# The returns of the routed rows: one choice scaled by ScalarE and added by TensorE in the PSUM bank

**Profile.** One profiled execution on the slowest core, in us unless ns is written; L12 is line 12 of the kernel. 1 busy time (PEld: TensorE's weight loads), 2 busy tenths in 40 slices (PEclk: granted clock), 3 DMA queues, 4 the chain that ended last, 5 costly groups with the idle time before them and its releaser, 6 DMA issues. The chain is left out here.

```text
span 2969.9 us, 52727 instructions
## 1 busy us (share of the span) xinstructions
PE 2411.7 (81%) x18555; PEld 2015.9 (68%) x18555; DVE 1550.9 (52%) x3135; ACT 1163.6 (39%) x2271; POOL 501.8 (17%) x812
## 2 busy tenths in 40 slices
PE   6989599869987849868968999999999999964266
PEld 4868489759965734658867777777777777744254
DVE  4636612232235751144637777777777777733455
ACT  3333222112213321123315666666666666614442
POOL 0000022112212110420001222222222222110043
PEclk9999799879988959978989999999999999977577
DMA  5000033134323120322773421433253452030243
GB/s 139 1 1 1 20 92 95 56 94 136 110 78 80 57 92 35 103 94 70 279 255 117 115 70 37 120 104 109 79 149 112 120 148 66 19 84 17 75 134 119
DMA packets 136392, 273.54 MB, mean 92 GB/s; under 512 B 33666, under 2 KB 70568, under 8 KB 133060
## 3 DMA queue, kind: packets, MB, share of 16 engines
q1 hardware_dynamic: 117332, 217.49, 23.4%
q0 software_dynamic: 18800, 52.69, 6.6%
HBM read 466.52 MB, written 65.74 MB: 179 GB/s over the span
## 5 line engine op out<-in xcount | busy, mean ns | idle before, releaser
L2669 PE MATMUL tx_ring<-g_ident,tx_p 128*128 128x128 f32 x2552 | 399.6, 283 | 42.8 <-DVE tx_p_t L2914 9.1
L2669 PEld LDWEIGHTS tx_ring<-g_ident,tx_p 128*128 128x128 f32 x2552 | 287.5, 142 | 148.5 <-DVE tx_p_t L2914 36.4
L2914 DVE COPY tx_p_t<-tx_ring 128x512 f32<-128x512 f32 x464 | 306.7, 687 | 147.9 <-PE tx_ring L2669 144.9
L2907 DVE TENSOR_REDUCE tx_neg_max<-tx_scores 128x1 f32<-128x1354 f32 x232 | 361.4, 1558 | 16.5 <-PE tx_scores L2657 16.5
L2803 ACT ACTIVATE tx_p<-tx_scores,tx_neg_max 128x1354 f32<-128x1354 f32 x232 | 322.4, 1390 | 104.6 <-DVE tx_neg_max L2907 103.5
L2657 PE MATMUL tx_scores<-tx_keys,tx_queries 96*128 96x512 f32 (+1 forms) x696 | 202.2, 399 | 14.1 <-DMA tx_queries<-tx_q_hi 11.2
L2810 ACT ACTIVATE tx_p_t<-tx_ring 128x384 f32<-128x384 f32 x232 | 113.2, 488 | 237.1 <-PE tx_ring L2669 233.6
L2709 PE MATMUL tx_ring<-tx_p_t,tx_values 128*32 128x128 f32 x5104 | 151.3, 274 | 16.5 <-ACT tx_p_t L2810 16.4
L2709 PEld LDWEIGHTS tx_ring<-tx_p_t,tx_values 128*32 128x32 f32 x5104 | 135.8, 110 | 27.6 <-ACT tx_p_t L2810 27.6
L3046 POOL TENSOR_SCALAR tx_std<-tx_mean_var 128x1 f32<-128x1 f32 x58 | 14.8, 254 | 768.3 <-DVE tx_mean_var L2978 401.4
L192 PE MATMUL ln_turned<-g_ident,g_xn 128*128 128x128 f32 x176 | 40.3, 415 | 118.1 <-DVE g_xn L179 118.1
(11 more groups left out here) (962 smaller groups left out, 5218.9 us busy)
## 6 DMA issues: line engine op xcount, KB each, us to landing
tx_keys<-expert_keys SPq DMA_DIRECT2D x696, 169.5 KB
lv1e_w<-in_L_ffn_W SPq DMA_DIRECT2D x232, 256.0 KB
tx_w<-in_L_ffn_W SPq DMA_DIRECT2D x58, 1024.0 KB
lv0e_w<-in_L_ffn_W SPq DMA_DIRECT2D x200, 256.0 KB
tx_values<-expert_values SPq DMA_DIRECT2D x58, 704.0 KB
tx_rows<-in_L_ffn_rows SPq DMA_DIRECT2D x29, 640.0 KB, 3.9
g_adj_t<-in_adj_t POOLq DMA_DIRECT2D x3, 3872.0 KB, 22.2
expert_values<-kv_v SPq DMA_DIRECT2D x8, 1408.0 KB, 6.5
```

The lines of the kernel that those rows point to most:

```text
L2669: last = nc.tensor.transpose(ring[u % 2][:, (t - t0) * P:(t - t0 + 1) * P], p[n % 2][:, t * P:(t + 1) * P], g.ident[:])
L2907: nc.vector.tensor_reduce(neg_max[:, n % 4:n % 4 + 1], sc[n % 2][:, 0:N], AX_X, ALU.max, negate=True)\
L2914: nc.vector.tensor_copy(p_t[:, n % TURNED, t0:t0 + nt, :], ring[u % 2][:, 0:nt * P].rearrange("p (t q) -> p t q", q=P))\
```

**Starting point.**

| | us |
|---|---|
| median of 3 runs | 2979.53 (2976.21 to 2981.72) |
| the profiled execution, its time | 2971.76 |
| the profiled execution, its span | 2969.9 |
| TensorE busy | 2411.7 (81%) |
| VectorE busy | 1550.9 (52%) |
| ScalarE busy | 1163.6 (39%) |
| mean granted TensorE clock | 0.901 of full |

**Task.**

```python
def _moe_level(x, Wr, W1, b1, W2, b2, k):          # L0, called twice
    probs = softmax(einsum('bsd,de->bse', x, Wr))
    _, top_idx = top_k(probs, k)
    dispatch = one_hot(top_idx, E).sum(axis=-2)
    ...
    return sum(y * probs[..., None], axis=2)

def _moe_forward(x, Wg, W1, b1, W2, b2, gamma, beta):   # L3
    topv, topi = top_k(xf @ Wg, 2)
    gate_w = softmax(topv)
    ...
    y = (y - mu) / sqrt(var + EPS) * gamma[None] + beta[None]
    y_sel = take_along_axis(y, topi[:, :, None], axis=1)
    out = sum(gate_w[:, :, None] * y_sel, axis=1)
```

**Change tried.** ScalarE scales the second choice's rows of a block into `scaled` (two buffers), TensorE adds them into the bank by a product with the identity after the bias product, and VectorE does one operation per block, first choice times its share plus the bank. TensorE now waits for the last scatter before the first bias product. The load's pieces are 2, 4 and 4 blocks. The bank of a mixed block is filled again from the step of the third block on. All five returns use it.

```diff
+            back.scale(act)      # at the end of ScalarE's program, in four places

-        for c, (b0, n) in enumerate(((0, 4), (4, 4), (8, full - 8))):
+        for c, (b0, n) in enumerate(((0, 2), (2, 4), (6, full - 6))):

     def there(self, eng, b):
-        eng.wait_ge(self.fetched[b // 4], 32 if b // 4 == CH - 1 else 16)
+        c = 0 if b < 2 else 1 if b < 6 else 2
+        eng.wait_ge(self.fetched[c], 32 if c == CH - 1 else 16)

-    def spread(self, pe, banks, late):
+    def spread(self, pe, banks, late, sent, counts):
...
             self.nc.tensor.matmul(banks[b % len(banks)][:, 0:D], self.plan.coef_t[:, b * P:(b + 1) * P], self.table[:],
-                                  start=not self.add, stop=True).then_inc(self.row_full, 1)
+                                  start=not self.add, stop=False)
...
+        for sem, count in zip(sent, counts):
+            pe.wait_ge(sem, count)
+        for b in range(len(banks)):
+            bias(b)
         for b in range(NB):
-            if b >= len(banks):
-                pe.wait_ge(self.first_done, b + 1 - len(banks))
+            n = rows_of(b)
+            pe.wait_ge(self.scaled_done, b + 1)
+            self.nc.tensor.matmul(banks[b % len(banks)][:, 0:D], self.g.ident[0:n, :], self.scaled[0:n, b % 2, :],
+                                  start=False, stop=True).then_inc(self.row_full, 1)
+            again = b - 2 + len(banks)
+            if len(banks) <= again < NB:
+                pe.wait_ge(self.mixed, b - 1)
                 if self.add:
-                    old(b)
-            bias(b)
+                    old(again)
+                bias(again)
+
+    def scale(self, act):
+        for b in range(NB):
+            n = rows_of(b)
+            self.there(act, b)
+            if b >= 2:
+                act.wait_ge(self.row_full, b - 1)
+            self.nc.scalar.activation(self.scaled[0:n, b % 2, :], self.g.made[0:n, b, 1, :], ACT.Copy,
+                                      scale=self.plan.share[0:n, b, 1:2]).then_inc(self.scaled_done, 1)

     def mix(self, dve, banks):
...
-            self.nc.vector.scalar_tensor_tensor(out=self.with_first[0:n, b % 2, :], in0=self.g.made[0:n, b, 0, :],
+            self.nc.vector.scalar_tensor_tensor(out=self.acc[0:n, b, :], in0=self.g.made[0:n, b, 0, :],
                                                 scalar=self.plan.share[0:n, b, 0:1], in1=banks[b % len(banks)][0:n, 0:D],
-                                                op0=ALU.mult, op1=ALU.add).then_inc(self.first_done, 1)
-            dve.wait_ge(self.first_done, b + 1)
-            self.nc.vector.scalar_tensor_tensor(out=self.acc[0:n, b, :], in0=self.g.made[0:n, b, 1, :],
-                                                scalar=self.plan.share[0:n, b, 1:2], in1=self.with_first[0:n, b % 2, :],
-                                                op0=ALU.mult, op1=ALU.add)
+                                                op0=ALU.mult, op1=ALU.add).then_inc(self.mixed, 1)
```

More of the change, by code:

```diff
@@ L1263, in _ @@
             pe.wait_ge(shared_added, NB)
-            back.spread(pe, spare + turned + row, lambda eng: eng.wait_ge(y_done, tiles))
+            back.spread(pe, spare + turned + row, lambda eng: eng.wait_ge(y_done, tiles), sent, all_sent)
         @block.scalar
@@ L1962, in __init__ @@
         self.table_dram, self.pads = table_dram, plan.experts if pads else 0
-        self.table, self.with_first = lent or (s.sb("ret_table", [plan.width, D]), s.sb("ret_first", [P, 2, D]))
+        self.table, self.scaled = lent or (s.sb("ret_table", [plan.width, D]), s.sb("ret_scaled", [P, 2, D]))
         self.table_loaded, self.row_full = s.sem("ret_table_loaded"), s.sem("ret_row_full")
-        self.first_done = s.sem("ret_first_done")
+        self.scaled_done, self.mixed = s.sem("ret_scaled_done"), s.sem("ret_mixed")
         self.fetched = [s.sem(f"ret_fetched{c}") for c in range(CH)]
@@ L2189, in _ @@
                     second(i - 1)
-            back.spread(pe, wide + turned + row, lambda eng: eng.wait_ge(y_done, tiles))
+            back.spread(pe, wide + turned + row, lambda eng: eng.wait_ge(y_done, tiles), sent, all_sent)
         def free_hidden(eng, i):
@@ L2216, in _ @@
                 last.then_inc(h_act, 1)
+            back.scale(act)
         @block.vector
@@ L2790, in ring_read @@
                     eng.wait_ge(drained[who], sum(1 for e, _ in after if e == who))
-            back.spread(pe, spare + ring, ring_read)
+            back.spread(pe, spare + ring, ring_read, stored, [16 * ((tiles + 1 - k) // 2) for k in range(2)])
         @block.scalar
@@ L3252, in _ @@
                 second(i)
-            back.spread(pe, spare + wide + turned + row, lambda eng: eng.wait_ge(y_done, tiles))
+            back.spread(pe, spare + wide + turned + row, lambda eng: eng.wait_ge(y_done, tiles), sent, all_sent)
         @block.scalar
```

**Outcome.** Slower: a run takes 0.71% more time than it did.

The changed kernel takes 2997.82 us (median of 10 runs, 2992.03 to 3006.24) against 2979.59 us for the kernel before beside it (10 runs, 2973.17 to 2983.74): ratio 1.0071, 95% interval 1.0056 to 1.0085. It is 18 us slower by the medians, and 21 us by the ratio. Its profiled execution took 2992.56 us, near the lower end of its runs, with a span of 2990.8 us against 2969.9. Every trace here is of one execution.

What follows compares the result with a forecast made beforehand. TensorE's clock was to decide the five returns: at half clock 6.8 us of bias products and 14.5 us of mix, given as 22 us against 15.6; about +24 us all cold, weighed to +15, giving 2995 us, range 2972 to 3007.

Steps and rivals of the forecast that it cites:

- the bias products at half clock come to nearly 7 us ahead of the mix: Last return, behind the last scatter: eight first bias products at half clock, 8 x 0.855 = 6.8 us.
- The saving of a smaller first piece: Load of the routed rows in each return: the first piece, half as large, can land about 1 us sooner.
- The 4 us per return forecast for the VectorE operation taken away: Mix of each return: one VectorE operation per block less, 0.48 us each, saves about 4 us per return.
- shallow products neither hold nor bring back the clock: TensorE in the returns: bias products, 8 rows deep, stay at 0.50; full-depth products restore the clock after some 4 us.
- a product costs 0.855 us at half clock: TensorE in the returns: one product takes 0.855 us at half clock, as two start 1.71 us apart from the next two.
- seventeen products at 0.855 us in the mix: Mix of the last return: 11 identity, 3 old and 3 bias products at half clock take 14.5 us.
- the first return, forecast at 19.3 us: First return, which has no old rows: 19.3 us at half clock against 16.
- a cold return: A return with TensorE at half clock to its end: 22 us against 15.6 in the last return.
- all five might stay cold: All five returns at half clock to their end: about +24 us for the kernel.
- a return in which the clock comes back midway: Any return where full-depth products bring TensorE's clock back midway: it costs 0 to 2 us.
- The forecast's +15 us: Whole kernel: all five cold (about +24 us) and clock back midway (0 to 2 us a return), weighed to +15 us.
- The forecast's way to the other side: Returns: dense bias products hold full clock, 0.6 us per block, each ends near 12 us, kernel 2962 us; faster 0.2.

**Why the forecast came true, and where it missed.**

The forecast was 2995 us, about 15 us slower, from TensorE at half clock. Measured were 2997.8 us, 18 us slower. The mechanism was right; that the number came so near is in part luck, as several terms were off in opposite directions.

**The main cause.** The kernel lost its time because the change put the mix of every block behind a TensorE product, and between these products stand the refills of three banks (residual and bias product of blocks 8 to 10), mostly at half clock. In the second return a block with a refill took 3.15 us, against 0.91 us when VectorE did both operations itself; three such blocks are 6.7 of the 7.5 us that this return lost (3 x (3.15 - 0.91)). At full clock, in the fourth and fifth return, such a block took 1.68 us, so of the 3.15 us the half clock is 1.47. Two runs, one without the refills and one without the shallow products, show it. With the residual and bias products of blocks 8 to 10 left out, the five returns fell from 106.0 to 84.3 us and the kernel took 2977.2 us, ratio 0.9996 to the kernel before. With every bias product replaced by one that is 128 rows deep, so that the clock came back, they fell to 84.1 us and the kernel took 2976.8 us, ratio 1.0004. The two savings are not to be added: each removes the same 22 us, and both kernels come to rest on the same limit, the last piece of the load (below).

**That the bias products at half clock come to nearly 7 us ahead of the mix, and the first mix later, was right for three returns.** The eight took 7.1 us in the first return. In the first, fourth and fifth return TensorE was at 0.50 when the load was issued, or fell to it within 1 us, and the first mix came 8.2 to 8.4 us behind the issue, against 5.5 to 5.9. In the second and third it was at 1.00 at the issue and fell only 2.4 and 4.2 us behind it, and the first mix came at 6.1 and 5.7 us; there all of the loss came in the mix. The saving of a smaller first piece was real on the load's side: ScalarE had it 3.6 to 3.8 us behind the issue in four returns, about 2 us sooner than VectorE had the old one, where 1 us was forecast (in the last return about 0.5 us). It was lost behind the bias products. With the pieces put back as before and the bias products ahead of the last scatter again the kernel took 2997.7 us: these two parts of the change are not what costs it. The 4 us per return forecast for the VectorE operation taken away are 5.3 us (11 x 0.48), and none of it was seen, as VectorE no longer set the pace.

**That shallow products neither hold nor bring back the clock was right, with a caveat on why.** The forecast read from the kernel before that a run of bias products, 8 rows deep, stays at half clock, and that deeper work brings it back (the rows it took this from, 2651 to 2656 us, are transposes, 128 deep). In the first return of the changed kernel TensorE was busy with bias products for all of 6 us and the granted clock stayed at 0.50. With extra identity products that kept TensorE at 1.00 up to the issue of the load, it still fell to 0.50 some 3 to 6 us later, in the first return with no idle time at all ahead of the fall, and the kernel took 3001.9 us. The Trainium skill, page "TensorE: Matmul & The Clock Gate", section "What's actually happening", has the gate follow how busy TensorE has been, the throttled state being the default and activity releasing it. This case's trace agrees with the throttled default (in the kernel before TensorE had no product for 6.4 us ahead of the first return's bias products, and the clock was at 0.50 when they began), and differs where "busy" is read as the engine's busy time: over 9 us of back-to-back products, 8 rows deep, stood at 0.50 in the kernel before. That the load of the rows does not by itself lower it was shown by the full-depth products: with them in place of the bias products the clock rose to 1.00 while the same load ran, and in the third return it stayed there from the issue to the end. These differ from the bias products in depth and in the data that they carry; which of the two counts is not separated.

**That a product costs 0.855 us at half clock was the mis-sized term.** It holds for a run of equal products. In the mix products of different depth alternate: in the first return they started 1.15 us apart, 0.3 us more than in a run, and three products, with two changes of depth among them, took 3.15 us in the second (1.05 each). The rows go with weights that were not loaded ahead: the weight load of a bias product among identity products started together with its product (581.27), after 0.65 us of idle time, where in a run of bias products it started 0.42 us ahead of its product (573.68 and 574.10). The forecast had seventeen products at 0.855 us in the mix, 14.5 us; the second return needed 17.4 from its first mix to its end, and the first return, forecast at 19.3 us, took 21.4. The forecast's sums also do not agree with one another: 6.8 us of bias products and 14.5 of mix make 21.3 us for a cold return and not the 22 that it gives, and its +24 us for all five fits the 21.3 (about +25), while 22 would give nearly +28.

**That all five might stay cold, at half clock to their end, was too much, and one gain was overlooked.** In the fourth and fifth return the clock came back 3 to 4 us behind the first identity product, and they cost 3.0 and 3.4 us more than before, not 6. The forecast had put a return in which the clock comes back midway at 0 to 2 us. And the stage behind the first return found TensorE at 1.00: its 22 transposes and 44 product records took 8.7 us instead of 14.5. The sum came near because these two made up for the dearer products: in the traces 26.3 us in the returns, less 5.9 behind the first. The forecast's +15 us was a weighing between +24, all cold, and 0 to 2 us a return, and not a count of which returns would be cold.

**Why there is no gain even with the clock back.** The forecast's way to the other side had each return end near 12 us at full clock, with 0.6 us per block. That could not be: the last piece of the load, which in the change holds blocks 6 to 10, was there only 12.2 to 12.4 us behind the issue. With full-depth products in place of the bias products ScalarE stood idle for 1.2 to 2.6 us in every return until that piece was there, the five blocks behind it took 4.5 to 4.8 us (ScalarE starts two blocks every 1.36 us), and the returns took 16.7 to 17.0 us. In the kernel before only blocks 8 to 10 stood behind the last pieces, and VectorE reached them at 12.8 to 13.2 us and did not wait. So the smaller first piece, meant to gain time, left more blocks behind the last one; what full-depth products give with the old pieces was not run. TensorE's products add less to this: three take 1.29 us there, more than the 0.91 us of VectorE's two operations, but the three blocks of a return with a refill lie before the wait for the last piece, which takes up most of what they cost. ScalarE's scaling took 0.51 us for a block by itself and not 0.42, and with only two buffers it waits for the identity product of two blocks earlier. The kernel before had TensorE beside the mix and not in it: with the same full-depth products put into it, TensorE's work in the second return ran at 1.00 and in the third at 0.50, and both returns took 16 us.

**What stays open:** when the clock comes back within a return. With only the scaling, the identity product and the new place of the refills left of the change, it came back midway in the second and fourth return and not in the third and fifth, with the same order of products in all four. As a cold return costs 4 us more than one where it comes back, this may also be why the runs of the changed kernel spread over 14 us (2992.03 to 3006.24); that is not shown.

**What to carry to other kernels.**

Before an operation moves to another engine, count what that engine already does between two blocks, and at what clock: 0.48 us of VectorE went, and up to three TensorE products, 1.3 to 3.15 us, came to stand in its place on the path. Work that ran beside the pacing engine (here the refills) is free only as long as its engine is not the one that is waited for. Where products 8 to 16 rows deep fill a stretch, as here, cost it at half clock even if TensorE is never idle. And when a load is cut into pieces, look at both ends: the first piece sets when the work can start, but the blocks behind the last piece set when it can end.

**What the runs showed of the hardware that was not expected.**

- TensorE's clock fell with no idle time ahead of it. In the first return of the kernel with TensorE kept busy it worked without a gap from 563.3, at 1.00; at 569.55 a run of products 8 rows deep began, broken only by a few full-depth ones, and at 574.8 the clock was at 0.50. In the last return of that kernel it then stayed at 0.50 for 19 us, busy throughout, though one product in three, and towards the end none, was shallow.
- The alternation of depths costs at full clock as well: three products, one of them shallow, took 1.68 us, and three full-depth ones of the same 256 columns 1.29 us.
